# A two-layer graph network on eight cores: one adjacency load parted in two

### What does this kernel compute?

```python
# layer 0
h = relu(layernorm(x))                       # x: 4096 x 128
a = adj + eye(4096)                          # adj: 4096 x 4096
d = rsqrt(sum(a, axis=1))
x = x + (d[:, None] * a * d[None, :]) @ (h @ W0) + b0
# layer 1
h = relu(layernorm(x))
w = where(adj < 1, exp(-(1 / adj - 1) ** 2 / 0.5), 0)
x = x + w @ (h @ W1 + B1)
```

### What does the change do?

The constants name row 5. `parted` takes the loads of a row and replaces the last, if it has more than two cells, by one with all but its last two cells and one with its last two. For row 5 the last load had four cells, so that two loads of two cells result. The column loads of step 4 that stand between the groups of row 5 keep their place. `place` then runs over the new list with unchanged rules, so the slots of this and of all later loads come from a walk with one load more. `place`, `sum_row` and all engine programs are as before.

```diff
 CONSTS_AT = 9
+TAIL, TAIL_ROWS = 2, (5,)
 ROW0_FROM = 1
...
+    def parted(row):
+
+        last = row[-1].cells
+        return row[:-1] + [Load("row", last[:-TAIL]), Load("row", last[-TAIL:])] if len(last) > TAIL else row
+
     loads = groups("row", 0, 0, PAIRS)
     for s in range(STEPS):
         if s + 1 < STEPS:
             row, (at, count) = groups("row", s + 1, s, PAIRS), HEADS[s]
             head = min(s + 2 + count, STEPS)
-            loads += row[:at] + groups("column", s, s + 2, head) + row[at:] + groups("column", s, head, STEPS)
+            first, rest = row[:at], row[at:]
+            if s + 1 in TAIL_ROWS:
+                first, rest = (first, parted(rest)) if rest else (parted(first), rest)
+            loads += first + groups("column", s, s + 2, head) + rest + groups("column", s, head, STEPS)
```

### What does the profiler show before the change?

One profiled execution on the slowest core, in us unless ns is written; L12 is line 12 of the kernel. 1 busy time (PEld: TensorE's weight loads), 2 busy tenths in 40 slices (PEclk: granted clock), 3 DMA queues, 4 the chain that ended last, 5 costly groups with the idle time before them and its releaser, 6 DMA issues.

```text
span 350.0 us, 4680 instructions; the slowest of 8 cores (345.3 to 350.0 us)
## 1 busy us (share of the span) xinstructions
PE 319.2 (91%) x1132; PEld 193.1 (55%) x1132; DVE 247.3 (71%) x419; ACT 147.9 (42%) x352; POOL 2.8 (1%) x20
## 2 busy tenths in 40 slices
PE   5993678892999699999999999999999999999997
PEld 2882434371445465555574856663664566766664
DVE  0379757968778878837998896938952989984441
ACT  3431230030303023030307935475699598789600
POOL 3000000000000000000000000000000000000000
PEclk9996669897699879999999999999999999999999
DMA  6999999999999999896979746599992020100000
GB/s 177 314 331 345 329 346 332 340 336 319 345 346 337 343 306 305 252 302 232 358 257 285 212 153 249 172 289 308 335 352 76 30 64 30 32 1 0 0 2 30
DMA packets 19385, 80.25 MB, mean 229 GB/s; under 512 B 2080, under 2 KB 2848, under 8 KB 13344
## 3 DMA queue, kind: packets, MB, share of 16 engines
q1 hardware_dynamic: 18352, 78.91, 67.8%
q10 hardware_dynamic: 1008, 1.05, 1.7%
HBM read 79.69 MB, written 0.26 MB: 228 GB/s over the span
## 4 chain that ended last, share of the span: by engine, by line
PE 61%; DMA 22%; DVE 9%; SPq 4%; issue 3%; DVEq 0%
PE bank L554 26%; DMA store<-adj_cells 22%; PE bank L559 12%; PE bank L634 7%; PE bank L573 6%; DVE row_part L863 5%; SPq L468 3%; PE bank L624 2%; PE bank L601 2%; PE bank L615 2%; DVE own_sum L941 1%; PE bank L536 1%; PE bank L645 1%; SPq L446 1%; DVE row_part L884 1%
## 5 line engine op out<-in xcount | busy, mean ns | idle before, releaser
L554 PE MATMUL bank<-store,support 128*128 128x512 f32 x308 | 148.1, 626 | 2.9 <-DMA store<-adj_cells 2.9
L554 PEld LDWEIGHTS bank<-store,support 128*128 128x128 f32 x308 | 61.2, 203 | 68.4 <-issue 67.2
L863 DVE TENSOR_TENSOR row_part<-row_part,store 128x1024 f32<-128x1024 f32 x46 | 56.3, 1225 | 24.6 <-DMA store<-adj_cells 21.3
L559 PE MATMUL bank<-store,support 128*128 128x256 f32 x280 | 68.7, 395 | 3.9 <-ACT support L718 3.9
L559 PEld LDWEIGHTS bank<-store,support 128*128 128x128 f32 x280 | 55.0, 198 | 20.7 <-issue 14.0
L695 ACT ACTIVATE degree<-bank 128x2 f32<-128x2 f32 (+1 forms) x15 | 2.6, 171 | 143.4 <-PE bank L536 143.4
L573 PE MATMUL bank<-store,support 128*128 128x512 f32 x64 | 28.4, 592 | 0.0
L634 PE MATMUL bank<-store 128*128 128x512 f32 x56 | 25.0, 593 | 0.0
L925 DVE TENSOR_TENSOR store<-store 128x1024 f32<-128x1024 f32 x16 | 19.4, 1221 | 7.9 <-ACT store L734 7.9
L912 DVE TENSOR_TENSOR store<-store 128x1024 f32<-128x1024 f32 (+3 forms) x26 | 21.7, 835 | 2.7
L941 DVE TENSOR_TENSOR own_sum<-own_sum,store 128x512 f32<-128x512 f32 x30 | 20.7, 690 | 3.0 <-DVE own_sum L941 0.5
(11 more groups left out here) (98 smaller groups left out, 288.6 us busy)
## 6 DMA issues: line engine op xcount, KB each, us to landing
store<-adj_cells SPq DMA_DIRECT2D x39, 1024.0 KB, 23.7
store<-adj_cells SPq DMA_DIRECT2D x22, 512.0 KB, 9.8
store<-adj_own SPq DMA_DIRECT2D x8, 1024.0 KB, 7.9
store<-adj_cells SPq DMA_DIRECT2D x31, 256.0 KB, 11.0
store<-adj_cells SPq DMA_DIRECT2D x8, 768.0 KB, 17.1
store<-x_turned SPq DMA_DIRECT2D x8, 256.0 KB, 6.2
store<-x_tiles SPq DMA_DIRECT2D x5, 256.0 KB, 2.5
store<-x_tiles ACTq DMA_DIRECT2D x3, 256.0 KB, 8.5
```

What stands on the lines that cost most here:

```text
L554: last = pe.matmul(bank[j][:, :].rearrange("p (h w) -> p h w", w=W), support[:, k, 0:D], cut, start=first, stop=False, skip_group_check=True)
L559: last = pe.matmul(bank[j][:, half], support[:, k, 0:D], store[:, slot, a, :], start=first and n == 0, stop=False, skip_group_check=True)
L863: add = dve.tensor_tensor(pair, pair, c[:, at:at + 2], ALU.add)
```

### What were the times without the change?

| what | us |
|---|---|
| three timed runs, median (lowest to highest) | 356.05 (354.54 to 359.24) |
| the profiled execution, span of its slowest core, core 7 | 350.0 |
| spans of the eight cores | 345.3 to 350.0 |
| TensorE matmul busy (core 7) | 319.2 (91%) |
| VectorE busy | 247.3 (71%) |
| ScalarE busy | 147.9 (42%) |
| adjacency and other data read | 79.69 MB, 228 GB/s over the span |

### What was expected?

The prediction took the stream of adjacency loads to bound the kernel where the change acts, with TensorE's chain from 120.83 us on. 356.05 - 0.6 gave about 355.4 us, 8 in 10 within 352.3 to 358.8.

### What happened to the run time?

The edit cost 1.3% of the run time.

The changed kernel took 359.55 us (median of 6 runs, 359.03 to 361.74), the kernel before 355.52 us (6 runs, 354.07 to 359.24). The ratio is 1.0126, with a 95% interval of 1.0095 to 1.0157: slower by 4.5 us by the ratio (0.0126 x 355.5), by 4.0 us between the medians, against a forecast of 355.4 us.

A forecast was written before the change was run, and what follows sets the result against it.

The forecast's parts named there:

- the gain at row 5: Before row 5's degree sums: adding two of the last four cells early starts these sums 0.5 to 0.7 us earlier.
- those 0.6 us should reach the end, as long as rows 6 to 8 keep their slack: From row 5's sums to the kernel's end: the 0.6 us gained carries through, if rows 6 to 8 keep their slack.
- the chain of the kernel before: After row 5: TensorE without a gap from 120.83 to 223.79 us, then a 10.94 us load that moves with it.
- the new slots: Every later load gets its slot anew, and with it the product it waits for; no term in the sum.
- the slower way: A late row's load gets a slot freed one or two products later (1.7 us each); TensorE waits once, about 359 us.

### Why was the prediction wrong?

The forecast was 355.4 us (356.05 us of the first runs less 0.6), no change within 2%, with 352.3 to 358.8 us as the range. The measured time was 359.55 us, 1.26% slower (interval 0.95 to 1.57%). That is within 2%, but above the range and on the other side of the small gain that was forecast.

**The cause.** The parting gave the placement one load more, and from there on other slots. The cells (8, 6) and (9, 6) of column 6 came to lie in slots 2 and 3, into which a block of the core's own rows, own piece 0, is loaded next. The load of that piece must wait until TensorE has multiplied these cells and VectorE has added them to the column sums. With TensorE's products numbered over the kernel, the product that last reads the two slots was number 43 before and is number 51 now, two products before TensorE wants the piece. It was issued at 151.6 us in the mean of the cores instead of 143.5. Before, it had landed only 1.5 to 2.9 us before it was used; now TensorE stood idle for it 1.1 to 4.1 us, and row 8's loads, behind it in the queue, came late too. Holding just this load until product 51 in the otherwise unchanged kernel gave a ratio of 1.0142 (1.0064 to 1.0219), with the measured loss of 1.0126 inside its interval. Keeping slots 2 and 3 free of these two cells in the changed kernel gave 0.9999 (0.9970 to 1.0027). The wait is enough for a loss of this size, and without it there is none.

**Right: the gain at row 5.** The forecast said that VectorE could close only its idle gap of 0.67 us before the last four cells of row 5, not save a whole add of 1.25 us. Measured, the stretch from the first of the last four adds to the fold (the add that joins the row's partial sums) fell from 6.06 us (mean of the cores) to 5.32 us, by 0.74 us. With the parting alone and every slot as before, TensorE's idle time before row 5's degree sums fell from 3.19 to 2.47 us and the kernel's ratio was 0.9981 (0.9948 to 1.0014); a gain that small is not told from none by these runs. (In the unparted kernel with the one wait added the idle time was 2.86 us, so part of the fall is scatter.) One reading beside it was off: the DMA engines were not 99% busy in every slice up to 120 us, the first 8.75 us had 69%; nothing hangs on it.

**Wrong: "those 0.6 us should reach the end, as long as rows 6 to 8 keep their slack".** They did not keep it. The step carried the gain at row 5 to the end over the chain of the kernel before, and the sum put the new slots at nothing: it took the old waits for the new ones, though all later slots are drawn anew. From row 7's degree sums to row 8's, 15.9 us became 20.6 us in the mean of the cores, 4.7 us more, about the timed loss (4.5 us by the ratio).

**Half seen: the slower way.** The forecast named, as the strongest way to the slower side, a load whose slot comes free one or two products later, and priced it at about 359 us (two products of 1.7 us). That this is near the measured time is luck. It looked for the load in a late row, at 245 us, where TensorE had 0.5 us of idle time. The load was another one, at 150 us, where the trace before showed no wait but little time to spare. It had to wait for a product eight later, and the loss was made of other terms (below). It was given too little weight too: at 359 us it lay just outside the forecast's own range. A change that redraws every later slot of a queue is not a small change, however small the edit.

**How a late load of one piece becomes 4.7 us.** In the mean of the eight cores TensorE waited 2.6 us for the piece, took 1.2 us longer for its eight products, and waited 0.6 us more before row 8's degree sums for loads queued behind the piece: 4.4 of the 4.7 us. On core 0 of the changed kernel, where row 7 to row 8 took 23.15 us, 7.2 us more than before, TensorE waited 4.13 us for the piece and then did its products in 6.54 us in place of 3.60: 4.13 + 2.94 = 7.07 us. Granted clock in stretches of that core (columns: stretch, length, busy time and number of instructions of TensorE matmul, its weight load, VectorE, ScalarE and GpSimd, granted clock, DMA share, GB/s):

```profile
154.00:156.00 2.00, 0.96 (x3) 0.13 (x1) 0.00 (x0) 0.64 (x3) 0.00 (x0) 1.00 0.65 213
156.00:158.00 2.00, 0.00 (x0) 0.00 (x0) 0.00 (x0) 0.00 (x0) 0.00 (x0) 1.00 1.00 336
158.00:158.50 0.50, 0.00 (x0) 0.00 (x0) 0.00 (x0) 0.00 (x0) 0.00 (x0) 0.54 1.14 344
158.00:160.00 2.00, 0.91 (x1) 0.50 (x2) 0.00 (x0) 0.00 (x0) 0.00 (x0) 0.51 1.02 287
160.00:162.00 2.00, 2.00 (x4) 0.89 (x3) 0.00 (x0) 0.00 (x0) 0.00 (x0) 0.50 1.08 287
162.00:164.00 2.00, 2.00 (x3) 0.80 (x3) 0.85 (x1) 0.00 (x0) 0.00 (x0) 0.50 0.91 266
165.00:166.00 1.00, 1.00 (x4) 0.48 (x3) 0.00 (x0) 0.00 (x0) 0.00 (x0) 1.00 0.90 299
```

TensorE did nothing from 154.96 (159.09 - 4.13) to 159.09 us. The clock fell from 1.00 (2.4 GHz) to 0.50 (1.2 GHz) at about 158 us, while TensorE still waited, stayed there for most of the eight products, and was back at 1.00 by 165 us. The Trainium skill, page "TensorE: Matmul & The Clock Gate", section "Part 1: The HAM clock gate (the "warmup" mystery)", says that "the default state is throttled, and activity releases the throttle"; the trace agrees: the clock fell while TensorE was idle and rose again while it worked, between these two levels. The cores where this happened set the time: cores 0, 2, 5 and 6 took 5.25 to 6.66 us for these products and had spans of 356.0 to 357.8 us; cores 1, 3, 4 and 7 took 3.67 us and had 350.9 to 352.6.

### What carries over to other kernels?

When an edit adds one item to a list that a greedy placement walks through, compare the two placements before forecasting: for each transfer, the items whose end frees its buffer (products and sums alike), how long before its use that comes, and how early it landed before. Here the list shows at once that the load of the block of own rows went from product 43 to product 51, with its use behind product 53, and the trace before shows that it could be 1.5 to 2.9 us later at most. A load in an in-order issue queue also holds all loads behind it, so a slot is dear when an urgent transfer needs it next, even if the cell put there is itself in no hurry.

### What did the runs show of the hardware that was not expected?

An idle time of TensorE of a few microseconds cost more than itself where it was among the longer ones. In the two kernels with the late piece (the change, and the one wait added to the kernel before), eight of the sixteen core records show idle times of 1.11 to 2.37 us before the products of own piece 0, a granted clock of 1.00, and the eight matmuls in 3.67 us. The other eight show 2.77 to 4.13 us, a granted clock that fell to 0.50, and the matmuls took 5.25 to 6.66 us. Since the slowest core is the metric, a wait that only some cores stretch this far counts in full.
